# Inverse Fourier step: two 64-row tiles along y, four groups of 32 columns along x

### What does this kernel compute?

```python
# image part: x (8, 64, 64, 3), four Fourier layers, M1 = M2 = 16 modes, width 64
def _spectral_conv(h, w1, w2):
    xf = jnp.fft.rfft2(h)
    top = jnp.einsum('bixy,ioxy->boxy', xf[:, :, :M1, :M2], w1)
    bot = jnp.einsum('bixy,ioxy->boxy', xf[:, :, -M1:, :M2], w2)
    of = jnp.zeros(xf.shape, dtype=xf.dtype)
    of = of.at[:, :, :M1, :M2].set(top)
    of = of.at[:, :, -M1:, :M2].set(bot)
    return jnp.fft.irfft2(of, s=(h.shape[-2], h.shape[-1]))
...
for l in range(LAYERS):
    sc = _spectral_conv(h, w1r[l] + 1j * w1i[l], w2r[l] + 1j * w2i[l])
    pw = jnp.einsum('bihw,oi->bohw', h, pw_w[l]) + pw_b[l][None, :, None, None]
    y = sc + pw
    mean = y.mean(axis=(0, 2, 3), keepdims=True)
    var = y.var(axis=(0, 2, 3), keepdims=True)
    y = (y - mean) * jax.lax.rsqrt(var + EPS)
    y = y * gamma[l][None, :, None, None] + beta[l][None, :, None, None]
    h = jax.nn.gelu(y, approximate=False)
...
# text part, over (8, 512 bytes, 512 positions) and four scales
for s in range(N_SCALES):
    z = xd / (abs_w * multiscale_widths[s] + 1e-05)[..., None]
    basis = jnp.exp(-0.5 * z * z) * jnp.cos(phase[..., None] + TWO_PI * z)
    basis_total = basis_total + basis * (amp_scale[..., None] * scale_weights[s] ** 2)
semantic_field = jnp.einsum('bsp,bsd->bpd', basis_total, amps)
```

### What does the change do?

The step along x writes its output rows in four groups of 32 instead of two of 64, so that abuf holds two image rows in each half of 64 partitions. The step along y then takes each half as a matmul of 64 rows and 128 output columns, so that the two 64 x 128 blocks that are zero as a whole are left out. The matmuls of the two halves go to different banks of a pair (hh = xh ^ cross), first straight, then crossed over; between the two the program puts the next pair's pointwise products and a wait for the first part. ScalarE's wait is for both banks of a pair at once. The constants are laid out to match.

```diff
@@ -45,7 +45,7 @@
 
 
 TILES_OF_CONSTANTS = {
-    "main": [("ident", 128), ("dft_y", 64), ("dft_x", 128), ("idft_x", 128), ("idft_x0", 64), ("idft_y", 256)],
+    "main": [("ident", 128), ("dft_y", 64), ("dft_x", 128), ("idft_x", 128), ("idft_x0", 32), ("idft_y", 256)],
     "text": [("cw1", 512), ("cb1", 1), ("cw2", 320), ("cb2", 1), ("cw3", 6), ("cb3", 1), ("emb", 68),
              ("vocab", 1), ("bytepos", ST), ("widths", SCALES), ("swts", SCALES), ("fc0", 128), ("fc0_b", 1),
              ("agd", 3)],
@@ -170,7 +170,7 @@
         f2_mm = sem("f2_mm"); s_act = sem("s_act"); s_dve = sem("s_dve"); mix_mm = sem("mix_mm")
         zt_ready = sem("zt_ready"); turn_mm = sem("turn_mm"); z2_ready = sem("z2_ready")
         i1_mm = sem("i1_mm"); inverse_in = sem("inverse_in"); ys_ready = sem("ys_ready"); y_in = [sem(f"y_in{i}") for i in range(NY)]
-        o_mm = sem("o_mm"); o_stats = sem("o_stats"); o_act = sem("o_act"); bn_dve = sem("bn_dve")
+        o_mm = sem("o_mm"); o_half = sem("o_half"); o_stats = sem("o_stats"); o_act = sem("o_act"); bn_dve = sem("bn_dve")
         bn_mm = sem("bn_mm"); bn_act = sem("bn_act")
         fc1_mm = sem("fc1_mm"); fc1_act = sem("fc1_act"); fc2_mm = sem("fc2_mm"); fc0_act = sem("fc0_act"); bn_rs = sem("bn_rs"); ft_ready = sem("ft_ready")
         img_in = sem("img_in")
@@ -962,7 +962,7 @@
                 act.wait_ge(lc_in, 16 * (l + 1))
                 for q in range(32):
                     xg, bp = q // BP, q % BP
-                    act.wait_ge(o_mm, 32 * l + q + 1)
+                    act.wait_ge(o_mm, 32 * l + 2 * (q // 2) + 2)
                     A(hbuf[:, bp, 512 * xg:512 * (xg + 1)], banks[OB[q % NO]][:, :], ACT.Identity,
                       bias=lcst[:, 64:65]).then_inc(o_act, 1)
                     basis_part(l, "out", q)
@@ -1240,16 +1240,19 @@
                     if p >= 2:
                         pe.wait_ge(ys_ready, 16 * l + 2 * (p - 2) + 2 if p < PAIRS - 1 else 16 * l + 2 * PAIRS - 2)
                     for h in range(2):
-                        for i in range(2):
-                            for r in range(2):
-                                rows, w = slice(64 * r, 64 * r + 64), c("idft_x", slice(64 * r, 64 * r + 64), lo=64 * h, n=64)
-                                if h + i + r == 0:
-                                    rows, w = slice(0, P), c("idft_x0")
-                                z = z2[p % 5][rows, :].rearrange("p (b i o) -> p b i o", i=2, o=C)[:, :, i, :]
-                                ins = mm(banks[2 + 2 * (p % 2) + r][64 * i:64 * i + 64, 256 * h:256 * (h + 1)], w, z,
-                                         start=True, stop=True)
-                                if h + i == 2:
-                                    ins.then_inc(i1_mm, 1)
+                        for xh in range(2):
+                            for i in range(2):
+                                for r in range(2):
+                                    rows = slice(64 * r, 64 * r + 64)
+                                    w = c("idft_x", rows, lo=64 * h + 32 * xh, n=32)
+                                    if h + xh + i + r == 0:
+                                        rows, w = slice(0, P), c("idft_x0")
+                                    z = z2[p % 5][rows, :].rearrange("p (b i o) -> p b i o", i=2, o=C)[:, :, i, :]
+                                    at = 64 * xh + 32 * i
+                                    ins = mm(banks[2 + 2 * (p % 2) + r][at:at + 32, 256 * h:256 * (h + 1)], w, z,
+                                             start=True, stop=True)
+                                    if h + xh + i == 3:
+                                        ins.then_inc(i1_mm, 1)
 
                 def pointwise(pair):
                     xg, jj = pair // 2, pair % 2
@@ -1280,20 +1283,30 @@
 
                 for i in range(NY):
                     pe.wait_ge(y_in[i], 16 * (2 * PAIRS // NY) * (l + 1))
+
+                def inverse_y(pair, cross):
+
+                    xg, jj = pair // 2, pair % 2
+                    for h in range(2):
+                        for xh in range(2):
+                            hh = xh ^ cross
+                            if h + xh == 2 and cross == 0 and 2 <= pair < 15:
+                                pe.wait_ge(o_act, 32 * l + 2 * pair + 4 - NO)
+                            rows, at = slice(64 * xh, 64 * xh + 64), 256 * h + 128 * xh
+                            ins = mm(banks[OB[(2 * pair + hh) % NO]][:, at:at + 128],
+                                     abuf[rows, 2 * xg + h, P * (2 * jj + hh):P * (2 * jj + hh + 1)],
+                                     c("idft_y", rows, lo=128 * xh, n=128), start=False, stop=(h == 1 and cross == 1))
+                            if h == 1:
+                                ins.then_inc(o_mm if cross else o_half, 1)
+                            elif pair + cross + xh == 0:
+                                ins.then_inc(inverse_in, 1)
+
                 for pair in range(16):
-                    xg, jj = pair // 2, pair % 2
-                    if pair >= 2:
-                        pointwise(pair)
-                    for hh in range(2):
-                        for h in range(2):
-                            if hh + h == 2 and NO <= 2 * pair + 2 < 32:
-                                pe.wait_ge(o_act, 32 * l + 2 * pair + 4 - NO)
-                            ins = mm(banks[OB[(2 * pair + hh) % NO]][:, 256 * h:256 * (h + 1)],
-                                     abuf[:, 2 * xg + h, P * (2 * jj + hh):P * (2 * jj + hh + 1)], c("idft_y"),
-                                     start=False, stop=(h == 1))
-                            if pair == 0 and hh == 0 and h == 0:
-                                ins.then_inc(inverse_in, 1)
-                        ins.then_inc(o_mm, 1)
+                    inverse_y(pair, 0)
+                    if 1 <= pair < 15:
+                        pointwise(pair + 1)
+                    pe.wait_ge(o_half, 32 * l + 2 * pair + 2)
+                    inverse_y(pair, 1)
                     basis_part(l, "out", 2 * pair)
                     basis_part(l, "out", 2 * pair + 1)
                     if pair == 2:
@@ -1601,11 +1614,11 @@
 
     idft_x = np.zeros((2, 64, P))
     idft_x[:] = inv.reshape(64, 2, 8, 4, 2).transpose(0, 1, 3, 4, 2).reshape(64, P)
-    idft_y = np.zeros((2, 4, 2, 8, 4, Y))
+    idft_y = np.zeros((2, 2, 2, 2, 8, 4, Y))
     wt = np.where(ky == 0, 1.0, 2.0)[:, None] / Y
     for i in range(4):
         for r, v in enumerate((wt * np.cos(ang.T), -wt * np.sin(ang.T))):
-            idft_y[:, i, r, :, i][:, order] = v.reshape(8, 2, Y).transpose(1, 0, 2)
+            idft_y[i // 2, :, i % 2, r, :, i][:, order] = v.reshape(8, 2, Y).transpose(1, 0, 2)
     return dft_y.reshape(P, 64), dft_x, idft_x.reshape(P, P), idft_y.reshape(P, 256)
 
 
@@ -1630,7 +1643,7 @@
     dft_y, dft_x, idft_x, idft_y = spectra()
     put("ident", np.eye(P, dtype=f4))
     put("dft_y", dft_y.astype(f4)); put("dft_x", dft_x.astype(f4))
-    put("idft_x", idft_x.astype(f4)); put("idft_x0", idft_x[:64, :64].astype(f4))
+    put("idft_x", idft_x.astype(f4)); put("idft_x0", idft_x[:64, :32].astype(f4))
     put("idft_y", idft_y.astype(f4))
     for b2 in range(2):
         r = 64 * b2
```

### What did one profiled run look like?

How to read it: one execution, slowest core, us unless ns; L and a number is a source line. 1 busy time by engine, 2 the same in 40 slices (tenths; PEclk the granted TensorE clock), 3 DMA queues, 4 the chain that set the end, 5 groups by cost and what they waited for, 6 DMA issues and landing times.

```text
span 1223.0 us, 27314 instructions
## 1 busy us (share of the span) xinstructions
PE 1022.1 (84%) x10510; PEld 625.7 (51%) x10510; DVE 736.2 (60%) x1159; ACT 678.6 (55%) x906; POOL 174.1 (14%) x171
## 2 busy tenths in 40 slices
PE   7999989978598989858997958799786798976597
PEld 3444668643357844445864425697443223442276
DVE  2001668757685856866684876586576464553368
ACT  2222255667784657786566778655777953026510
POOL 1000002211201311210131220022114200000022
PEclk9777898889798889979888988977997899879889
DMA  2000656750045664014684203567200001100001
GB/s 76 21 17 1 200 147 220 227 193 3 10 105 174 234 175 155 1 33 117 211 266 145 83 0 82 154 207 217 56 1 34 1 3 37 35 1 1 1 9 31
DMA packets 46023, 112.62 MB, mean 92 GB/s; under 512 B 10344, under 2 KB 10344, under 8 KB 45864
## 3 DMA queue, kind: packets, MB, share of 16 engines
q1 hardware_dynamic: 36224, 92.81, 24.2%
q10 hardware_dynamic: 9216, 16.78, 5.6%
q0 software_dynamic: 448, 1.19, 0.3%
HBM read 73.80 MB, written 1.18 MB: 61 GB/s over the span
## 4 chain that ended last, share of the span: by engine, by line
PE 55%; issue 21%; DVE 10%; ACT 6%; POOL 4%; DMA 2%; DVEq 1%; POOLq 0%; ACTq 0%; SPq 0%
PE bank L1222 10%; PE bank L1207 6%; PE bank L1249 4%; PE bank L1174 4%; PE bank L1110 3%; PE bank L1184 3%; PE bank L1558 2%; PE bank L1099 2%; DVE eb L554 2%; PE bank L1384 2%; PE bank L1128 2%; DMA abuf<-stage 2%; POOL basis L404 2%; POOL eb L402 2%; PE bank L1138 2%
## 5 line engine op out<-in xcount | busy, mean ns | idle before, releaser
L1291 PE MATMUL bank<-cst,abuf 128*128 128x256 f32 x512 | 132.9, 402 | 21.7 <-ACT hbuf L966 11.2
L1222 PE MATMUL bank<-big 128*64 128x16 f32 x4096 | 141.4, 216 | 7.0 <-issue 7.0
L1222 PEld LDWEIGHTS bank<-big 128*64 128x64 f32 x4096 | 138.1, 148 | 17.7 <-issue 17.6
L601 DVE BATCH_NORM_STATS2 stats<-hbuf 128x6 f32<-128x512 f32 x128 | 85.1, 688 | 94.6 <-ACT hbuf L966 91.4
L1291 PEld LDWEIGHTS bank<-cst,abuf 128*128 128x128 f32 x512 | 93.7, 194 | 86.5 <-issue 46.5
L542 DVE TENSOR_SCALAR rb<-xd,tv 128x512 f32<-128x512 f32 x128 | 106.8, 876 | 17.1 <-DVE xd L536 12.8
L893 ACT ACTIVATE eb<-xd,tv 128x512 f32<-128x512 f32 x128 | 85.5, 716 | 50.1 <-POOL basis L404 41.2
L398 POOL TENSOR_TENSOR basis<-eb 128x512 f32<-128x512 f32 x32 | 41.5, 1296 | 498.5 <-DVE eb L554 444.3
L1207 PE MATMUL bank<-cst,abuf 128*64 128x64 f32 x2048 | 81.2, 250 | 15.3 <-DMA abuf<-stage 15.1
L904 ACT ACTIVATE rb<-rb 128x1024 f32<-128x1024 f32 x64 | 67.7, 1058 | 42.0 <-DVE rb L547 30.9
L554 DVE SCALAR_TENSOR_TENSOR eb<-eb,tv,rb 128x512 f32<-128x512 f32 x128 | 89.7, 742 | 0.0
(11 more groups left out here) (270 smaller groups left out, 1524.9 us busy)
## 6 DMA issues: line engine op xcount, KB each, us to landing
big<-wspec SPq DMA_DIRECT2D x128, 512.0 KB, 5.6
abuf<-stage SPq DMA_DIRECT2D x64, 256.0 KB, 3.5
abuf<-big ACTq DMA_DIRECT2D x64, 256.0 KB, 4.3
abuf<-toks SPq DMA_DIRECT2D x8, 256.0 KB, 3.5
abuf<-big SPq DMA_DIRECT2D x8, 256.0 KB, 3.3
posb<-pos SPq DMA_DIRECT2D x4, 256.0 KB, 3.6
posb<-pos POOLq DMA_DIRECT2D x4, 256.0 KB, 7.2
out<-tok SPq DMA_DIRECT2D x32, 32.0 KB, 1.6
```

The source lines that it names most:

```text
L601: V.bn_stats(stats[:, q, :], hbuf[:, q % BP, 512 * (q // BP):512 * (q // BP + 1)]).then_inc(o_stats, 1)
L1222: ins = mm(banks[p % 2][64 * i:64 * i + 64, :].rearrange("p (b k r) -> p k b r", b=B, r=2)[:, kx], wring[:, n % NW, 512 * i + C * k:512 * ...
L1291: ins = mm(banks[OB[(2 * pair + hh) % NO]][:, 256 * h:256 * (h + 1)], abuf[:, 2 * xg + h, P * (2 * jj + hh):P * (2 * jj + hh + 1)], c("idf ...
```

### How long did it take before?

| what | value |
|---|---|
| time, median of 3 | 1220.06 us (1212.07 to 1220.8) |
| profiled execution | 1224.72 us, span 1223.0 us |
| granted TensorE clock, mean | 0.876 of full speed |
| TensorE matmul busy | 1022.1 us, 84% of the span |
| TensorE weight load busy (overlaps it) | 625.7 us, 51% |
| VectorE busy | 736.2 us, 60% |
| ScalarE busy | 678.6 us, 55% |
| GpSimd busy | 174.1 us, 14% |
| chain that ended last | PE 55%, issue 21%, DVE 10%, ACT 6%, POOL 4%, DMA 2% |

### What did the forecast say?

The prediction took the step along y to be paced by the loop through ScalarE, VectorE and GpSimd, not TensorE. It summed 1220 - 3.5 (shorter eviction waits) + 1.6 (step along x) to about 1218 us, range 1202 to 1232.

### Faster or slower?

The kernel now needs 0.72% more time.

| | before | after |
|---|---|---|
| time, median | 1220.06 us (17 runs) | 1226.08 us (17 runs) |
| ratio, 95% interval | | 1.0072 (1.0041 to 1.0104) |
| mean granted clock of the profiled run | 0.876 | 0.864 |

The ratio compares the means of the executions within 1.5% of the fastest one of their kernel (15 of 17 before, 16 of 17 after), which lie 8.8 us apart, while the medians of all are 6.0 us apart. A second set of runs gave 1.0070 (1.0035 to 1.0106). The executions of one kernel spread over some 20 us, so the two profiled executions by themselves (span 1223.0 us before, 1220.2 us after) say little of the whole; a single stage, which comes four times in each, says more.

What follows compares the result with a forecast made beforehand.

Steps and rivals of the forecast that it cites:

- the way to a loss that the prediction named, along x: Step along x: eight small tiles overlap incompletely, each call 0.45 us longer, 14 us in all; over 1% slower given 0.18.
- 3 to 4 us of gain from evictions that wait less: Step along y: of the 5.5 us that ScalarE's evictions waited for matmuls, 3 to 4 us counted as gain.
- the first pair of a layer: Step along y: each layer's first eviction wait stays, since both banks of a pair now finish together.
- the freed time becomes waiting of TensorE: Step along y: the loop through ScalarE, VectorE and GpSimd sets the pace, so freed TensorE time becomes waiting.
- the half that was expected: Step along y: eight matmuls, two at a time on the row halves, should about halve a pair's 1.99 us.
- the 60 us that a stage paced by TensorE would have gained: Step along y: if TensorE set the pace, 64 x 0.95 us would go, time near 1160 us; the prediction rejected this.
- 1.6 us, 0.05 us in each of 32 calls: Step along x: extra weight loads and issues of 16 matmuls instead of 8 add 0.05 us per call, 1.6 us.
- continuously busy: Step along x: TensorE taken to be never idle there, so the extra 0.05 us per call adds to the time.

### Why was the prediction wrong?

It said 1218 us, a little faster; the time was 1226.08 us, slower by a ratio of 1.0072 (1.0041 to 1.0104). That the time still lies within the stated 1202 to 1232 us is due to the width of that range, not to the mechanism: the way to a loss that the prediction named, along x, is not the one that was taken.

**The main cause.** The changed step along y holds back a pair of banks. It puts the next pair's pointwise products between the two halves of a pair's matmuls, and lets ScalarE evict only when both banks are done. Twice in a layer ScalarE is away for long with the text field, TensorE runs out of banks and stands (3.37 and 4.03 us, where the kernel before stood 0.67 and 2.15), and in 14 of the 16 cases of its two profiles comes out at half its clock; then the products, 1.98 us instead of 1.09, lie ahead of the rest of the pair, and ScalarE waits 0.7 to 0.9 us. In the two other cases the products took 1.37 and 1.09 us, and ScalarE did not wait. With 0.4 us at the start of the stage this makes 1.7 us per layer: 256.8 us for the stage (the step along y with its evictions, four layers) instead of 249.9, 6.9 of the 8.8 us that the whole lost. Three edits show the cause of the stage's loss: moving the products behind the pair took the stage to 250.9 us; keeping TensorE busy ahead of the two waits, in the changed order, took it to 251.0; the changed order with the old matmuls, and with everything else as before, took it to 263.2 us and the whole to 1.0098. How much of the whole's loss it is, is less certain, as told under what stays open.

**The step that failed: 3 to 4 us of gain from evictions that wait less.** The prediction read that evictions waited only 5.5 us for matmuls, and took most of it as gained, since the matmuls get shorter. The wait became 11.0 us. It had seen that both banks of a pair now finish together, but reckoned with that only for the first pair of a layer. It was right that the freed time becomes waiting of TensorE, and gave this waiting no price: behind it TensorE ran at half speed, and the new order had put work for later ahead of a result that ScalarE needed. When a pair is *ready* is not set by how long its matmuls are, but by what stands ahead of its last one in TensorE's order, and by the clock at that moment. The timeline of the kernel before hinted at both: at one place TensorE stood 2.15 us, and the matmul behind it took 1.22 us, where the same matmul behind a stand of 0.67 us took 0.70. Following ScalarE's next eviction from there in the new order would have given a wait of some 0.7 us, as an estimate from these rows.

**Right: the halved matmuls themselves.** From the start of a pair's matmuls to the start of what followed them the kernel before took 1.93 us (296.05 to 297.98 in its timeline); after, two parts side by side take 1.10 us at the full clock (288.31 to 289.41), near the half that was expected. As the prediction said, TensorE doesn't set the stage's pace, and the rest became waiting: its waits for evictions grew from 11.2 to 37.8 us, and none of the 60 us that a stage paced by TensorE would have gained came to the whole. The Trainium skill says of this, on the page TensorEngine Tiling (Array Packing), under Performance Considerations, that tiling makes TensorE faster but not the emptying of PSUM; the trace agrees, with matmuls busy 102.5 us instead of 132.9 and evictions 79.3 instead of 79.7.

**The step along x: not the loss that was feared, its small cost left open.** The prediction gave it 1.6 us, 0.05 us in each of 32 calls for more weight loads and issues, a figure that it took from no row. Two calls take 3.20 us instead of 3.24, and the change along x alone had ratios of 1.0037 (1.0001 to 1.0072) and 0.9993 (0.9963 to 1.0023); both intervals allow 1.6 us, which is 1.0013, and the second allows nothing as well. So eight tiles of 64 rows and 32 columns do run side by side, and the way to 14 us more that was named as the strongest on the slow side never opened. (A quarter of a call of 1.62 us is 0.41 us and not 0.45, 13 us in all; the argument stays the same.) TensorE was not "continuously busy" around these calls, though: it was busy 30.0 of 35.0 us in such a stretch of the kernel before (215 to 250 us). And a cost of another kind appeared than was priced. At the seventh matmul of a layer's fourth call TensorE stood 0.2 to 3.7 us for no wait that the profile shows, one to three times in each of the eight profiles with the new step along x (0.8 to 7.6 us in sum), and never in the two with the old one. Whether it adds to the time is not shown, as such standstills occur in other places in every kernel.

**The clock's part.** Behind the stand of 3.37 us TensorE was granted 0.50 of its speed, the 1.2 GHz level of 2.4, and in that whole stage 0.83 instead of 0.97. The page TensorE: Matmul & The Clock Gate of the Trainium skill, in Part 1, says that the throttled state is the default and activity lifts it; the trace agrees, with 0.50 right behind the idle 3.37 us. In this stage the lower clock by itself cost little: with the products behind the pair the clock of the stage was nearly as low, 0.80 to 0.90 in the layers of its two profiles, and the stage only 1.0 us over that of the kernel before in four layers. It cost where slow work lay ahead of something that ScalarE was about to need.

**What stays open.** In the changed kernel the stage accounts for 6.9 and 8.2 us of a loss of 8.8 and 8.5 in its two sets of runs. But the cures of the stage gave back less in the whole than in the stage. With the products behind the pair the stage is back to within 1.1 us, and the whole took 1.0062 and 1.0049 of the time before, where the changed kernel took 1.0072 and 1.0070; with TensorE kept busy it took 1.0053 and 1.0028. So some 5 to 6.5 us of the kernel with the products behind the pair have no shown cause. The profiles don't place them: outside of the step along y the ten profiled executions take 963 to 974 us, with no order by kernel, and the one of the kernel before is among the longest. Two candidates are untested. One is a lower clock outside of this stage: the mean granted clock of the runs was 0.88 in the kernel before and with the change along x alone, 0.87 with TensorE kept busy, and 0.86 with the products behind the pair and in the changed kernel. The other is TensorE's standstills without a shown wait. Up to the last eviction they sum to 7.0 us in the kernel before and to 7.7 to 13.5 in the nine other profiles, the longest of them in the changed step along x:

```profile
PE bank L1222 <- issue: 7.0, 6, 1.8
```

```profile
PE bank L1252 <- issue: 7.6, 3, 3.7
PE bank L1222 <- issue: 5.0, 5, 1.3
PE bank L1207 <- issue: 0.2, 1, 0.2
```

(The waits of TensorE for "issue", in us in total, times, longest: the kernel before, and the changed kernel with TensorE kept busy, second run. L1252 is the changed step along x; L1222 is mix, L1207 the forward step along x.)

### What carries over to other kernels?

Before a faster matmul is counted as gain or as nothing, take the places where the consumer comes back from other work, and list what TensorE's order puts ahead of the next result that it needs, at the half clock if TensorE stands there. Work for later (here the next pair's products) belongs behind the work that completes a result, even where it would fill a short wait. A stage's length in several layers of one trace can show a cause of half a per cent that whole times, spread by 20 us, cannot; whether the whole follows the stage is a question of its own, and here it followed only in part.

### What did the runs show of the hardware that was not expected?

The part of the kernel behind the last layer is the same in every kernel here, and its length varied by 10 us from profile to profile, with the granted clock. The windows of the kernel before and of the changed one, from 0.4 us behind the last eviction to the end:

```profile
933.31:1223.03 289.72, 227.35 (x1180) 111.56 (x1180) 151.84 (x281) 114.44 (x181) 35.78 (x23) 0.88 0.06 12
```

```profile
940.24:1220.22 279.98, 216.97 (x1180) 107.42 (x1180) 151.84 (x281) 113.70 (x181) 35.78 (x23) 0.91 0.06 13
```

The same 1180 matmul records, 0.88 against 0.91 of the clock, and 9.7 us between them. The ten profiles of this study lie between 280.0 and 289.9 us there, with 0.91 of the clock in the three shortest and 0.87 to 0.89 in the six longest; the changed kernel itself took 280.0 and 288.3. This is why the profiled execution of the slower kernel had the shorter span: 9.7 us less here, 6.9 us more in the step along y.

And sixteen matmuls of 256 columns on tiles of 64 x 32 took no longer than eight on tiles of 64 x 64, at either clock, where the call ran through: from the first to the last start of one call 1.26 us against 1.27 at the full clock, and 2.31 against 2.39 at half.
